# An attention walk laid out anew: output projection and second norm in the next batch, projections in halves, three slots for h

## What was changed

The output projection, the second norm and its transposes of a batch move from the end of that batch's heads into steps 3 to 12 of the next batch's (the entries with -1). QR, QN and WO are each split: the stage with a slash does the first half of its matmuls, the one without it the second half and all that other engines do. For WO the halves are two parts of one accumulation. The walk begins at step 3 of a batch instead of 4. Since h of a batch is now needed for longer, `h_sb` has three slots in place of two. The scores wait for the rotary part of q head by head instead of by groups of four, and for half of the keys at heads 0 and 8 instead of all at head 0. The semaphore increments called `gate`, which nothing waited for, are gone, and the wait for the bank at the border of two batches is for its last user alone.

```diff
-EARLY = 4
+EARLY = 3
 STEPS = HEADS + PT_LAG + 2
 FILL = {
-    4: [("LOAD", 1, 0), ("QR", 0, 3)],
-    6: [("LNS", 1, 0)],
-    7: [("LNR", 1, 0)],
-    8: [("LNN", 1, 0)],
-    10: [("XT", 1, 0)],
-    11: [("XT", 1, 1)],
-    13: [("QR", 1, 0)],
-    14: [("CKV", 1, 0), ("KR", 1, 0)],
-    16: [("QN", 1, 0)],
-    17: [("QR", 1, 1)],
-    18: [("QN", 1, 1)],
-    20: [("V", 1, 0)],
-    21: [("KRX", 1, 0)],
-    22: [("KN", 1, 0), ("V", 1, 1)],
-    STEPS: [("KN", 1, 1), ("WO", 0, 0), ("WO", 0, 1), ("LN2S", 0, 0)],
-    STEPS + 1: [("LN2R", 0, 0), ("LN2N", 0, 0)],
+    3: [("LOAD", 1, 0), ("WO/", -1, 0)],
+    4: [("WO", -1, 0)],
+    5: [("WO/", -1, 1), ("LNS", 1, 0)],
+    6: [("WO", -1, 1), ("LN2S", -1, 0), ("LNR", 1, 0)],
+    7: [("QR/", 0, 3), ("LNN", 1, 0), ("LN2R", -1, 0)],
+    8: [("QR", 0, 3), ("LN2N", -1, 0)],
+    9: [("XT", 1, 0)],
+    10: [("XT", 1, 1)],
+    11: [("X2T", -1, 0)],
+    12: [("X2T", -1, 1)],
+    13: [("QR/", 1, 0)],
+    15: [("QR", 1, 0)],
+    16: [("CKV", 1, 0)],
+    17: [("KR", 1, 0)],
+    18: [("QN/", 1, 0), ("KRX", 1, 0)],
+    19: [("QN", 1, 0), ("V", 1, 0)],
+    20: [("KN", 1, 0), ("QN/", 1, 1)],
+    21: [("QN", 1, 1), ("V", 1, 1)],
+    22: [("QR/", 1, 1)],
+    STEPS: [("QR", 1, 1), ("KN", 1, 1)],
+    STEPS + 1: [("QR/", 1, 2)],
     STEPS + 2: [("QR", 1, 2)],
-    STEPS + 3: [("X2T", 0, 0), ("X2T", 0, 1)],
 }
...
-        h_sb = sb("h_sb", [P, 2, TT, DIM])
+        h_sb = sb("h_sb", [P, 3, TT, DIM])
...
-        q_rope_in = [sem(f"q_rope_in{g}") for g in range(4)]
+        q_rope_in = [sem(f"q_rope_in{h}") for h in range(HEADS)]
...
+        def batches():
+
+            for n in range(-1, BATCH + 1):
+                use = 0
+                for stage, ahead, part in ORDER:
+                    if 0 <= n + ahead < BATCH:
+                        yield stage, n + ahead, part, use % 2
+                    use += stage in SHARED
...
+                if whole == "QR":
+                    wait(pe, xt_lo_ready, b, 2, 2)
+                    for i in halves(stage):
+                        last = three(ps[:, i * SEQ:(i + 1) * SEQ],
+                                     [(rope_weight(k, n, i), x_of(k, slice(0, SEQ))) for k in range(KD)])
...
+                if whole == "WO":
+                    wait(pe, o_lo_ready, b, 4, 4)
+                    for i in halves(stage):
+                        last = three(ps[:], [((o_hi[:, g, tile], o_lo[:, g, tile]), weight(WO + g * DIM, DIM))
+                                             for g in range(2 * i, 2 * i + 2)], first=i == 0, final=i == 1)
+                if stage == "S":
+                    if n == 0:
+                        wait(pe, kr_ready, b, 1, 1)
+                    pe.wait_ge(q_rope_in[n], 32 * (b + 1))
+                    if n % 8 == 0:
+                        wait(pe, kn_act, b, 2, n // 8 + 1)
+                        wait(pe, kn_dve, b, 2, n // 8 + 1)
+                        pe.wait_ge(q_nope_in[n // 8], 128 * (b + 1))
```

More of the change, by code:

```diff
@@ L554 @@
 ORDER = attention_order(FILL)
-FIRST = [(stage, 0, n) for stage, ahead, n in ORDER if ahead == 1]
-LAST = [s for s in ORDER if s[1] == 0]
 SHARED = ("XT", "CKV", "KR", "QN", "QR", "KN", "V", "WO", "X2T")
@@ L609, in attention @@
         tables_in = sem("tables_in")
-        h_in = [sem(f"h_in{i}") for i in range(2)]
+        h_in = [sem(f"h_in{i}") for i in range(3)]
         stat_done, var_ready, guess_ready, newton, xn_ready = (
@@ L614, in attention @@
             for n in ("stat_done", "var_ready", "guess_ready", "newton", "xn_ready"))
-        gates = {e: sem(f"gate_{e}") for e in ("sp", "pool", "dve")}
         done = {k: sem(f"done_{k}") for k in SHARED + ("S", "PT", "PV")}
@@ L632, in at @@
         def at(b, per, n):
-            return b[0] * (2 * per) + (b[1] * per + n)
+            return b * per + n
         def wait(eng, s, b, per, n):
             value = at(b, per, n)
-            if not isinstance(value, int) or value > 0:
+            if value > 0:
                 eng.wait_ge(s, value)
@@ L663, in _ @@
         def _(sp):
[L664 to L672, removed]
-                        for j in range(4):
[L674 to L692, removed]
@@ L694, in _ @@
-            walk(sp, stages)
+            for stage, b, n, bank_use in batches():
+                if stage == "QR":
+                    wait(sp, q_rope_ready, b, 4, n + 1)
+                    wait(sp, done["S"], b, HEADS, 4 * n + 4 - HEADS)
+                    for j in range(4):
+                        for i in range(2):
+                            sp.dma_start(q_t[32 * i:32 * i + 32, 4 * n + j, :],
+                                         q_cos[32 * j:32 * j + 32, n % 2, i, :]).then_inc(q_rope_in[4 * n + j], 16)
+                if stage == "QN":
+                    wait(sp, q_nope_ready, b, 2, n + 1)
+                    wait(sp, done["S"], b, HEADS, 8 * n + 8 - HEADS)
+                    for i in range(2):
+                        for j in range(4):
+                            sp.dma_start(q_t[ROPE:DQK, 8 * n + 4 * i + j, :],
+                                         q_nope[32 * j:32 * j + 32, n, i, :]).then_inc(q_nope_in[n], 16)
+                if stage == "LN2S":
+                    wait(sp, h2_ready, b, 2, 2)
+                    sp.dma_start(h2_dram[bass.ds(b * SEQ, SEQ), :].rearrange("(t q) d -> q t d", q=P),
+                                 h_sb[:, b % 3]).then_inc(h2_stored, 16)
+                if stage == "X2T" and n == 1:
+                    wait(sp, x2_ready, b, 2, 2)
+                    sp.dma_start(x2_dram[:, :, bass.ds(b * SEQ, SEQ)], x2_t[:]).then_inc(x2_stored, 16)
@@ L703, in normalise @@
                 wait(pool, done["XT" if j == 0 else "X2T"], b, 2, 0)
-                gate(pool, "pool")
                 for t in range(TT):
-                    pool.tensor_scalar(xn[j][:, t, :], h_sb[:, b[1] % 2, t, :], lnt[j][:, 4, t:t + 1],
+                    pool.tensor_scalar(xn[j][:, t, :], h_sb[:, b % 3, t, :], lnt[j][:, 4, t:t + 1],
                                        lnt[j][:, 5, t:t + 1], ALU.mult, ALU.add).then_inc(xn_ready[j], 1)
@@ L712, in add_rope @@
                 pool.tensor_tensor(q_cos[:, n % 2], q_cos[:, n % 2], q_sin[:, n % 2], ALU.add).then_inc(q_rope_ready, 1)
[L714 to L739, removed]
@@ L741, in _ @@
-            walk(pool, stages)
+            for stage, b, n, bank_use in batches():
+                if stage == "LNN":
+                    normalise(0, b)
+                if stage == "LN2N":
+                    normalise(1, b)
+                if stage == "QR":
+                    add_rope(b, n)
+                if stage == "REC":
+                    wait(pool, recip_ready, b, HEADS, n + 1)
+                    for t, cols in enumerate((slice(0, P), slice(P, 3 * P))):
+                        ins = pool.tensor_scalar(probs[:, n % RING, cols], probs[:, n % RING, cols],
+                                                 recips[:, n, t:t + 1], 1.0, ALU.mult, ALU.mult)
+                    ins.then_inc(norm_ready, 1)
+                if stage == "KRX":
+                    wait(pool, kr_read, b, 1, 1)
+                    pool.tensor_tensor(kr_s[:], kr_a[:], kr_b[:], ALU.add).then_inc(kr_sum, 1)
+                    wait(pool, kr_sum, b, 1, 1)
+                    wait(pool, done["S"], b, HEADS, 0)
+                    pool.tensor_scalar(k_t[0:ROPE, :, :], kr_s[:].unsqueeze(1).to_broadcast([ROPE, HEADS, SEQ]),
+                                       1.0, 0.0, ALU.mult, ALU.add).then_inc(kr_ready, 1)
@@ L759, in guess @@
                 act.activation(lnt[j][:, 2, :], lnt[j][:, 1, :], ACT.Exp, scale=-0.5).then_inc(guess_ready[j], 1)
[L761 to L788, removed]
-                    if stage == "QN":
-                        wait(act, done["QN"], b, 2, n + 1)
-                        if b[1]:
-                            act.wait_ge(q_nope_in[n], 128 * b[1])
-                        act.activation(q_nope[:, n], ps[:].rearrange("q (i s) -> q i s", i=2), ACT.Copy).then_inc(q_nope_ready, 1)
-                    if stage == "KN":
-                        wait(act, done["KN"], b, 2, n + 1)
-                        wait(act, done["S"], b, HEADS, 0)
-                        for j in range(2):
-                            ins = act.activation(k_t[ROPE:DQK, 8 * n + j:8 * n + j + 5:4, :],
-                                                 ps[32 * j:32 * j + 32, :].rearrange("q (g s) -> q g s", g=2), ACT.Copy)
-                        ins.then_inc(kn_act, 1)
-                    if stage == "V":
-                        wait(act, done["V"], b, 2, n + 1)
-                        wait(act, done["PV"], b, 4, -4)
-                        act.activation(v_sb[:, half, n, :], ps[:], ACT.Copy).then_inc(v_ready, 1)
-                    if stage == "X2T":
-                        wait(act, done["X2T"], b, 2, n + 1)
-                        wait(act, x2_stored, b, 16, 0)
```

(223 more changed lines are left out.)

139 lines of the change are left out of this document (removed).

## What the kernel has to compute

```python
h = _L0_tok_ref(x, ...)
h = h + attn(_layernorm(h))
h = h + ffn(_layernorm(h))

# attn: B = 16, S = 256, DIM = 512, H = 16 heads, DH = 32, D_ROPE = 64, LATENT = 128
q = (x @ Wq).reshape(B, S, H, DH + D_ROPE)
q_nope, q_rope = q[..., :DH], q[..., DH:]
c_kv = x @ Wdkv
k_nope, v = split((c_kv @ Wukv).reshape(B, S, H, 2 * DH), DH)
k_rope = x @ Wkr
q_rope, k_rope = rope(q_rope), rope(k_rope)
scores = (q_nope . k_nope + q_rope . k_rope) / sqrt(DH + D_ROPE)   # causal
out = softmax(scores) @ v
return out.reshape(B, S, H * DH) @ Wo
```

## The kernel as it stood

| | |
|---|---|
| time, median of 3 | 1818.61 us (1816.27 to 1818.83) |
| the profiled execution | 1817.95 us, span 1816.2 us |
| TensorE matmul busy | 1656.9 us, 91% of the span |
| VectorE, ScalarE, GpSimd busy | 790.3, 757.3, 662.0 us |
| attention in the span | from about 190 to 1070 us |
| granted TensorE clock, mean | 0.985 of full speed |

### Its profile

How to read it: one execution, slowest core, us unless ns; L and a number is a source line. 1 busy time by engine, 2 the same in 40 slices (tenths; PEclk the granted TensorE clock), 3 DMA queues, 4 the chain that set the end, 5 groups by cost and what they waited for, 6 DMA issues and landing times. The chain is left out here.

```text
span 1816.2 us, 33017 instructions
## 1 busy us (share of the span) xinstructions
PE 1656.9 (91%) x11552; PEld 1408.4 (78%) x11552; DVE 790.3 (44%) x2378; ACT 757.3 (42%) x2054; POOL 662.0 (36%) x895
## 2 busy tenths in 40 slices
PE   1888699999999999999999959999999999999998
PEld 1888678778888778888778847888888888888887
DVE  8995356655556655556655543111111121111111
ACT  5761254554555554555554543232232323232321
POOL 2884244444454444445444439620201011111110
PEclk9999799999999999999999988999999999999999
DMA  1352112222122222122222124210101020101000
GB/s 52 118 157 86 44 45 61 63 67 66 40 58 61 64 66 67 40 59 61 63 65 68 39 63 153 92 69 0 69 0 69 0 69 0 69 3 66 15 31 23
DMA packets 101410, 104.69 MB, mean 58 GB/s; under 512 B 17056, under 2 KB 75296, under 8 KB 101280
## 3 DMA queue, kind: packets, MB, share of 16 engines
q1 hardware_dynamic: 81856, 88.15, 15.7%
q10 hardware_dynamic: 19424, 14.88, 2.8%
HBM read 44.24 MB, written 33.55 MB: 43 GB/s over the span
## 5 line engine op out<-in xcount | busy, mean ns | idle before, releaser
L1182 DVE TENSOR_TENSOR g_lo<-g_raw,g_hi 128x512 fp32r<-128x512 f32 x128 | 98.8, 772 | 547.2 <-ACT g_hi L1174 547.2
L1171 ACT ACTIVATE g_raw<-up_bank,b 128x512 f32<-128x512 f32 x128 | 88.1, 688 | 500.6 <-PE up_bank L1202 500.6
L943 PE MATMUL shared<-xt_hi,whi 128*128 128x256 f32 x896 | 265.7, 297 | 2.2 <-DVE xt_lo L890 1.5
L814 ACT ACTIVATE probs<-probs,neg_max 128x128 f32<-128x128 f32 (+1 forms) x512 | 227.4, 446 | 88.2 <-DVE neg_max L919 85.5
L728 POOL TENSOR_SCALAR probs<-probs,recips 128x128 f32<-128x128 f32 (+1 forms) x512 | 209.3, 424 | 133.2 <-DVE recips L924 133.2
L945 PE MATMUL shared<-xt_hi,wlo 128*128 128x256 f32 x896 | 250.1, 279 | 0.0
L944 PE MATMUL shared<-xt_lo,whi 128*128 128x256 f32 x896 | 249.9, 279 | 0.0
L1200 PE MATMUL up_bank<-x_hi,up_hi 128*128 128x512 f32 x512 | 203.6, 398 | 12.4 <-POOL up_lo L1151 11.6
L1201 PE MATMUL up_bank<-x_lo,up_hi 128*128 128x512 f32 x512 | 203.1, 397 | 0.0
L1213 PE MATMUL out_bank<-down_lo,g_hi 128*128 128x512 f32 x512 | 202.4, 395 | 0.0
L1214 PE MATMUL out_bank<-down_hi,g_lo 128*128 128x512 f32 x512 | 202.3, 395 | 0.0
(11 more groups left out here) (164 smaller groups left out, 3096.3 us busy)
## 6 DMA issues: line engine op xcount, KB each, us to landing
q_t<-q_cos SPq DMA_DIRECT2D x512, 32.0 KB, 1.9
mixed<-ystage SPq DMA_DIRECT2D x32, 256.0 KB, 2.3
h_sb<-mixed ACTq DMA_DIRECT2D x32, 256.0 KB, 3.3
q_t<-q_nope SPq DMA_DIRECT2D x256, 32.0 KB, 1.9
h_dram<-h_sb SPq DMA_DIRECT2D x16, 512.0 KB, 2.8
x_dram<-x_t SPq DMA_DIRECT2D x16, 512.0 KB, 3.4
x_raw<-x_dram SPq DMA_DIRECT2D x32, 256.0 KB, 5.7
res<-h_dram SPq DMA_DIRECT2D x8, 1024.0 KB, 5.6
```

Source lines behind the costliest of these rows:

```text
L814: ins = act.activation(probs[:, n % RING, cols], probs[:, n % RING, cols], ACT.Exp, bias=neg_max[:, n, t:t + 1], scale=-1.0, accum_out=sum ...
L943: pe.matmul(out, lh, rh, start=n == 0, stop=False)
```

## On the chip

Change in run time: -0.92%.

The changed kernel takes 1799.66 us (median of 4, 1798.78 to 1800.94) against 1817.44 us: ratio 0.9908, 95% interval 0.9892 to 0.9923. The profiled execution took 1798.78 us, its span is 1797.0 us.

The account below looks back on a forecast made before the run. The prediction took TensorE to set the pace, with about 52 us of idle time in attention to win. From 1818.6 us it took 36 us of waits and added 5 us for matmul spacing: 1788 us, range 1772 to 1808.

Parts of the forecast that it names:

- the small waits: TensorE's waits in attention: transposes for normalised rows, 24.6 us without the entry, 0.8 us each; scores for row maxima, 20.9 us.
- its idle time of 52 us in the steady stretch: Fifteen attention batches, about 226 to 1020 us: TensorE idles 6.5%, 3.5 us a batch; the change can only win this.
- 36 us of them: Attention waits expected to go: 17 of 24.6 us for normalised rows, 15 of 20.9 for maxima, 4 of small ones.
- the sum of 1788 us: Whole kernel: 1818.6 us less 36 us of waits won, plus 5 us lost to wider matmul spacing.
- The rival forecast: GpSimd's queue in two steps: both normalised tiles 2 us later in 30 cases, 60 us, about 1830 us; slower given 0.07.
- 5 us are lost: Projection matmuls moved under the heads: some 10 us a batch, at 3.5% about 0.35 us a batch, 5 us in all.
- the entry stays: Entry into attention: 17.5 us of the transposes' 42.1 us wait for normalised rows, expected to remain.

## Review

### Why the prediction had the direction and the range, but not the mechanism

The forecast was 1788 us, in a range of 1772 to 1808, for 1818.6 us before; measured were 1799.7 us. The gain came out at 18 us where 31 were forecast, and its parts were wrong in both directions. That the time fell into the range is luck in part, for errors cancelled: the parts of the change beside the table won 18 us that the forecast left out, the layout without its new wait won another 36 us (1799.0 to 1762.7 us, told below), near the 31 forecast, and the new wait took 37 us back.

**The main cause of the measured time.** The layout took away the small waits in the steady stretch, 3.4 us a batch, and made one new wait of 2.45 us ahead of the first product with v, behind which TensorE ran at half clock for 3.4 us in nine of fifteen batches (53.9 us a batch with the half clock, 52.2 without, 54.3 in the kernel before). So the layout as a whole netted nothing on top of the rest of the change: with the old table and start of the walk under the changed code (three slots, finer waits, no increments) the kernel took 1799.0 us. With head 3's transposed probabilities copied by ScalarE instead of VectorE, and nothing else altered, it took 1762.7 us, 53 us less than the 1815.9 us of the kernel before in the same comparison: 37 us of that, the distance to the 1799.7 us of the whole change, are what the new wait and the half clock behind it cost, an estimated 15 us of them the half clock (nine batches, 1.7 us each).

- *TensorE sets the pace, and its idle time of 52 us in the steady stretch is all that can be won.* Right: with the new wait gone as well (head 3's copy on ScalarE) TensorE was busy 297.0 of 300 us, and 53 us were won. A batch took 54.3 us, though, where the forecast had some 53. The listed idle time is also a little too short: a matmul's recorded duration of 0.28 us ends 0.16 us after the next one could start (0.12 us apart), so each listed wait begins that much late; with six small waits in a batch this is an estimate of 1.0 us a batch.
- *Most of the small waits go, 36 us of them.* Too low for the listed waits: all of those for normalised rows and for maxima went from the steady stretch, about 51 us with the small ones (3.4 us in each of 15 batches). The halves alone do not take the waits for maxima away: with the projection, the second norm and its transposes put back, in the order of the kernel before, and all else kept, 21.2 us of them were there again and the time was 1814.6 us, 16 us more than with the old table. So in these places the halves and the rest of the new order pay only together with the move.
- *The step that failed: what is packed into a step was counted for TensorE alone, and the sum of 1788 us had no term for the other engines' queues.* The half projections fill TensorE in steps 3 to 8, and the same steps gave VectorE two output additions, two sets of statistics, two Newton chains and a rope product. VectorE's share of the span rose only from 44 to 45%, which tells nothing of one stretch of 5 us: from 602.6 us on it worked with no break of more than 0.05 us, the copy of head 3 stood last in that queue, and the product with v started 0.10 us after it.
- *The rival forecast came near the mechanism.* It said that GpSimd's ordered queue, with a rope sum and both norms in two steps, might deliver both normalised tiles 2 us late, 60 us in all, for 1830 us (a figure without working: 1788 and 60 make 1848). The collision came, but on VectorE, and it was paid at the product with v: 15 waits of 2.45 us, 37 us, and the half clock behind them. The third operation of the second norm's Newton chain, on 128x2 numbers, took 1.22 us instead of 0.17 us because GpSimd was at its rope sum; with the rope sum put after the norm on GpSimd alone it took 0.17 us, the wait fell to 1.39 us and the kernel took 1770.5 us. The Trainium skill, "SBUF — State Buffer", section "Who interferes with whom", says that VectorE shares one pair of ports with GpSimd, which the first to start holds for its whole instruction, and that a `tensor_scalar` in a two-port mode, or a `tensor_tensor` with both inputs in SBUF beside a GpSimd instruction that reads SBUF, contends for it. The trace agrees (0.17 to 1.22 us for the one, 0.16 to 0.42 us for the other beside GpSimd, and 0.69 us either way for a `tensor_tensor` that reads PSUM); whether the `tensor_scalar` ran in such a mode it does not show.
- *5 us are lost because matmuls start 0.118 us apart beside the heads.* The spacing is as read, but no loss can be told from it: a batch less its listed waits was 50.9 us before and, in batches without half clock, 49.8 us after.
- *The change can only win idle time through the layout; the entry stays.* What the text passed over were the parts of the change beside the table. The increments that nothing waited for stood between a wait and the work on GpSimd and VectorE, 0.1 to 0.2 us in each hop from one engine's result to the next engine's start; left out of the kernel before, with nothing else altered, they gave 1806.9 us, 9.3 us less (7 to 16 by the interval). The rest of the changed code, the finer waits among it, gives some 5 to 8 us more under the old table (1799.0 us). What these parts are worth under the new layout was not tried.

What stays open is why the half clock follows some of the 2.45 us waits and not others. It came with none of the waits of 1.39 us at the same place in the steady stretch, and with all fifteen waits of 4.3 us in the kernel whose second norm stood behind the last query group at the end of its own batch (1874.3 us).

### What to carry to other kernels

When work is spread to fill the busiest engine, add up for each step what every other engine gets in it, in its own order, and look for the copy or the sum that the next product needs and that stands last in that queue; a share of the whole span hides it. A wait that a profile puts down to nobody is settled fastest by moving the suspected producer to another engine: one entry in a list was worth 37 us here. Price the small parts of a change too: here an increment that did nothing cost 0.1 to 0.2 us on every hop of a chain near the critical path.

### What the hardware showed that was not expected

- Two kinds of small VectorE operations on SBUF waited for GpSimd's current instruction to end: a 128x2 `tensor_scalar` took 1.22 us beside a 1.27 us sum, against 0.17 us alone, and a 128x2 `tensor_tensor` 0.42 against 0.16 us (1.25 us where it started 0.03 us after the sum, in the kernel with the norm put back behind the last query group). They ended 0.01 to 0.03 us after GpSimd's instruction. Reciprocals of the same size did not wait (0.16 us either way), nor did a 128x2 `tensor_tensor` that started 0.02 us after GpSimd's instruction (0.18 us, 14 times).
- Nine of fifteen waits of 2.45 us, in a stream that was otherwise dense, were followed by a stretch at half clock (0.50 from 609.0 to 612.4 us), which made the batch 1.7 us longer. With the wait gone a batch took 50.9 us, so a wait cost 3.0 us with such a stretch and 1.3 us without, net of the 0.4 us of other waits that came, where the list shows 2.45 for both.
